# Cross-attention and a routed feed-forward on one core: the latents' products and the gate weights take other places in the loop over groups

## The chip, the core and the metric

One core of a Trainium2 chip runs the whole program. The metric is the device time of one execution in microseconds; lower is better. A trace of one profiled execution shows what each engine did: PE (TensorE) multiplies and transposes into PSUM, DVE (VectorE) and ACT (ScalarE) read PSUM and work elementwise, POOL (GpSimd) does small work and indirect DMAs, and SP issues the plain DMAs.

## What is computed

The reference, cut to what matters (32 sequences of 128 tokens, model width 512):

```python
kv_c = kv @ W_kvc                        # latents of the context, 512 -> 128
q_c  = q @ W_dq                          # q = layernorm(x), 512 -> 192
q_nope, q_rope = q_c @ W_uq, rope(q_c @ W_qr)       # 16 heads
k_nope, v, k_rope = kv_c @ W_uk, kv_c @ W_uv, rope(kv_c @ W_kr)
scores = (q_nope . k_nope + q_rope . k_rope) * scale, masked by seg_id
x = x + (softmax(scores) @ v) @ W_o
logits = layernorm(x) @ w_gate           # 8 experts
top_logits, top_idx = top_k(logits, 2); weights = softmax(top_logits)
x = x + sum_k weights_k * ( silu(x' wi_0[e_k]) * (x' wi_1[e_k]) ) wo[e_k]   # x' = layernorm(x)
```

## The kernel before

**Stages.** A prologue folds the weights: W_uk is absorbed into the queries (A0, A1), and W_uv with W_o becomes Bo. Then a hardware loop runs over groups of two sequences (256 tokens): 15 of the 16 groups go through the loop, and the last group runs as straight code behind it. The loop is software pipelined: one turn does the attention of group g and, where `more` is true, also makes the queries, latents and keys of group g+1. Behind the groups lies the feed-forward stage with indirect DMAs (gather rows, multiply with the weights of an expert, add rows to the output).

**Precision.** Products run as three matmuls (the helper `three`, lines 629 to 631): high part by high part, high by low, low by high. Each result in PSUM is therefore drained twice: ACT writes the high part (`hi`, line 1019) and DVE the low part by subtraction (`lo`, line 1261). A PSUM bank is free when DVE's read is done.

**Order.** All order is written out by hand, one function `group` per engine; each engine runs its queue in order and waits on semaphores. Scores of the 16 heads stand in four fixed banks (0 to 3), the output projection in bank 4. Everything else in the loop takes turns in three banks, 5, 6 and 7. The table `BODY_NAMES` is the list of these results in PE's order, and a result's place in it gives its bank: it takes the bank of the result three places ahead, and PE must wait until that one is drained. The names: `pt` + sequence + quarter are transposed probabilities (4 transposes each, line 763), `pv` the sums with the latents (function `sums`, three 512-column matmuls), `qr` the rotary queries (5 matmuls), `qt` their transposes (line 682, after POOL has added the two rotated halves in `rotc`), `kv` the latents (12 matmuls of 256 columns, function `latents`), `kvc` the keys, `qa0` to `qa7` the absorbed queries (two heads each, 10 matmuls of 256 columns), `xt` and `lg` the router's input and logits, `rk` the ranks of tokens in their expert's list.

**The two places.** The first is in the second sequence of the group. PE does `pt11` (second sequence, second quarter), the latents `kv`, the sums `pv10`, `pt12`, the transposes `qt00`, the rotary queries `qr01`, the sums `pv11`. ACT drains `kv` twice (kvT, line 1076, and kvT_hi, line 1077); DVE subtracts kvT_lo (line 1392). The second is at the end of a turn. DVE's `choose` finds each token's two experts from the logits, sends the difference of the two logits (`gap`) to ACT for the exponential (`egap`, function `gate`, line 1092, behind ACT's part of `qa4`), and ends with den = 1 + egap (line 1454) and its reciprocal (line 1455), the gate weights. Behind `choose` in DVE's queue stand the low parts of `qa4` and `qa5`, then `place`, which turns ranks into list slots. PE does `qa4`, `qa5`, `rk`, `qa6`, `qa7`.

Of the kernel before, what the change touches and what calls it, by code (L numbers as in the profile page):

```python
# [114 lines left out]
class Splits:  # L115
# [12 lines left out]

BODY_NAMES = """pt00 pt01 pv00 pt02 pv01  pt03  pv02 qc pv03 pt10 qr00 pt11 kv pv10 pt12 qt00
    qr01 pv11 pt13 pv12 qr10 qt01 pv13 kvc qr11 qt10 xt0 krt qt11 qa0 qa1 qa2 xt1 qa3 lg qa4 qa5 rk
    qa6 qa7""".split()
OWN_KINDS = ("pt", "pv", "xt", "lg", "rk")
# [31 lines left out]
def xattn_moe_program(nc, x, x_t, ctx, itok, W_kvc, W_dq, W_up, W_qr, W_kr, W_o,  # L166
# [5 lines left out]
    with top:  # L172
# [453 lines left out]
        def _(pe):  # L626
# [77 lines left out]
            def latents(u, r, gn, t_hi=aT_hi, t_lo=aT_lo):  # L704

                pe.wait_ge(ctx_split, gn + 1)
                o = wait_free(pe, u, "kv", r)
                for c in range(DC):
                    ins = three(o[:, 0:GT], wkvc_hi[:, c, :], wkvc_lo[:, c, :], t_hi[:, c, :], t_lo[:, c, :],
                                c == 0, c == DC - 1)  # L710
                fill(u, "kv", ins)
# [105 lines left out]
            def group(u, r, g, more):  # L817

                scores(g, 0, 0)
                scores(g, 0, 1)  # L820
                scores(g, 0, 2)
                scores(g, 0, 3)
                probs_turn(u, r, g, 0, 0)
                scores(g, 1, 0)
                probs_turn(u, r, g, 0, 1)
                sums(u, r, 0, 0)
                scores(g, 1, 1)
                probs_turn(u, r, g, 0, 2)
                sums(u, r, 0, 1)
                project(u, r, g, 0, 0)  # L830
                probs_turn(u, r, g, 0, 3)
                scores(g, 1, 2)
                sums(u, r, 0, 2)
                project(u, r, g, 0, 1)
                if more:
                    queries(u, r, g + 1)
                sums(u, r, 0, 3)
                project(u, r, g, 0, 2)
                scores(g, 1, 3)
                probs_turn(u, r, g, 1, 0)  # L840
                project(u, r, g, 0, 3)
                if more:
                    rotary(u, r, 0, 0)
                probs_turn(u, r, g, 1, 1)
                if more:
                    latents(u, r, g + 1)
                sums(u, r, 1, 0)
                probs_turn(u, r, g, 1, 2)
                if more:
                    rotary_turn(u, r, g + 1, 0, 0)  # L850
                    rotary(u, r, 0, 1)
                sums(u, r, 1, 1)
                project(u, r, g, 1, 0)
                probs_turn(u, r, g, 1, 3)
                sums(u, r, 1, 2)
                project(u, r, g, 1, 1)
                if more:
                    rotary(u, r, 1, 0)
                    rotary_turn(u, r, g + 1, 0, 1)
                sums(u, r, 1, 3)  # L860
                project(u, r, g, 1, 2)
                if more:
                    keys(u, r)
                    rotary(u, r, 1, 1)
                    rotary_turn(u, r, g + 1, 1, 0)
                project(u, r, g, 1, 3)
                turn_out(u, r, g, 0)
                if more:
                    keys_turn(u, r, g + 1)
                    rotary_turn(u, r, g + 1, 1, 1)  # L870
                    for i in range(3):
                        absorbed(u, r, i)
                turn_out(u, r, g, 1)
                if more:
                    absorbed(u, r, 3)
                logits(u, r)
                if more:
                    absorbed(u, r, 4)
                    absorbed(u, r, 5)
                count_ranks(u, r, g)  # L880
                if more:
                    absorbed(u, r, 6)
                    absorbed(u, r, 7)


            u = U_PRO
# [128 lines left out]
        def _(act):  # L1015
# [83 lines left out]
            def group(u, r, g, more):  # L1099
                exps(g, 0, 0)  # L1100
                exps(g, 0, 1)
                turned(u, r, "pt00")
                exps(g, 0, 2)
                turned(u, r, "pt01", "pv00")
                exps(g, 0, 3)
                turned(u, r, "pt02")
                exps(g, 1, 0)
                turned(u, r, "pv01")
                if more:
                    rows(g + 1, g)  # L1110
                turned(u, r, "pt03")
                turned(u, r, "pv02")
                exps(g, 1, 1)
                if not more:
                    split(0)
                exps(g, 1, 2)
                if more:
                    q_high(u, r)
                turned(u, r, "pv03")
                if more:  # L1120
                    context(u, r, g + 1)
                turned(u, r, "pt10")
                exps(g, 1, 3)
                turned(u, r, "pt11")
                if more:
                    latents(u, r)
                turned(u, r, "pv10", "pt12")
                if more:
                    rotary(u, r, 0, 0)
                if not more:  # L1130
                    split(1)
                turned(u, r, "pv11", "pt13", "pv12")
                if more:
                    rotary(u, r, 0, 1)
                turned(u, r, "pv13")
                if more:
                    hi(u, "kvc", r, flat(kv_hi[:, :, :]), 0, GT)
                    rotary(u, r, 1, 0)
                if not more:
                    split(2)  # L1140
                turned_out(u, r, 0, g + 1 + more)
                if more:
                    keys_turned(u, r)
                    rotary(u, r, 1, 1)
                    for i in range(3):
                        absorbed(u, r, i)
                turned_out(u, r, 1, g + 1 + more)
                if more:
                    absorbed(u, r, 3)
                    absorbed(u, r, 4)  # L1150
                gate(g)
                if more:
                    for i in range(5, 8):
                        absorbed(u, r, i)

            u = U_PRO
# [99 lines left out]
        def _(dve):  # L1256
# [174 lines left out]
            def choose(u, r, g):  # L1431

                n = [0, 6]
                o = wait_filled(dve, u, "lg", r)
                k = bank_of(u, "lg")
                dve.tensor_copy(flat(lgs[:, :, :]), o[:, 0:GB * E]).then_inc(drained[k], 1)
                hold(dve, drained[k], u.before("lg", r)[1] + 1)
                dve.max(top8[:, 0, :], lgs[:, 0, :])
                step(n, logit_step, dve.max(top8[:, 1, :], lgs[:, 1, :]), g)
                dve.nop(nofuse=True)  # L1440
                dve.max_index(idx8[:, 0, :], top8[:, 0, :], lgs[:, 0, :])
                step(n, logit_step, dve.max_index(idx8[:, 1, :], top8[:, 1, :], lgs[:, 1, :]), g)
                dve.tensor_tensor(gap[:, :], top8[:, :, 1], top8[:, :, 0], ALU.subtract).then_inc(gap_ready, 1)
                step(n, logit_step, dve.tensor_copy(idxf[:, :, :], idx8[:, :, 0:2]), g)
                iota = cst[:, C_IOTA8:C_IOTA8 + E].unsqueeze(1).to_broadcast([P, 4, E])
                step(n, logit_step, dve.tensor_tensor(
                    chosen[:, :, :, :].rearrange("p s k e -> p (s k) e"), iota,
                    idxf[:, :, :].rearrange("p s k -> p (s k)").unsqueeze(2).to_broadcast([P, 4, E]),
                    ALU.is_equal), g)
                dve.tensor_tensor(both[:, :, :], chosen[:, :, 0, :], chosen[:, :, 1, :], ALU.add)\  # L1450
                    .then_inc(both_ready, 1)

                dve.wait_ge(egap_ready, g + 1)
                step(n, logit_step, dve.tensor_scalar(den[:, :], egap[:, :], 1.0, None, ALU.add), g)
                step(n, logit_step, dve.reciprocal(gates[:, :, 0], den[:, :]), g)
                assert n[0] == n[1]
# [63 lines left out]
            def group(hs, u, r, g, more):  # L1520
# [33 lines left out]
                if more:  # L1554
                    rotary(u, r, g + 1, 0, 0)
                quarters(hs, u, r, "pt11")
                if more:
                    latents_low(hs, u, r)
                residual(g, 0)
                quarters(hs, u, r, "pv10")  # L1560
                if not more:
                    split(1)
                quarters(hs, u, r, "pt12")
                normalise(g, 1, 3)
                if more:
                    rotary_low(hs, u, r, 0, 0)
# [27 lines left out]
                choose(u, r, g)  # L1594
                if more:
                    absorbed(hs, u, r, 4)
                    absorbed(hs, u, r, 5)
                place(u, r, g)
                if more:
# [390 lines left out]
```

## Time and profile before

| | us |
|---|---|
| median of 3 runs | 1663.15 |
| the runs | 1663.15, 1669.02, 1662.5 |
| profiled execution | 1669.09 |
| its span, first to last instruction | 1667.1 |
| busy over the span: PE | 1559.7 (94%) |
| DVE | 1166.1 (70%) |
| ACT | 754.5 (45%) |
| POOL | 507.9 (30%) |

The profile reads the engines' busy time over the span; an engine's idle time is put down to the instruction that ended it. Matmuls overlap in the trace, since a following one starts before the modelled end of the one ahead, so PE's real pace is read from start to start. All times of rows are microseconds from the span's start.

### The profile page before, as it was taken

To read this page: it belongs to the slowest core of one execution; us is meant where nothing else is said; L and a number is where in the kernel's file an instruction comes from. 1 tells how busy PE (TensorE), PEld (TensorE's weight loads), DVE (VectorE), ACT (ScalarE), POOL (GpSimd) and SP (SyncE) were. 2 spreads that over 40 slices of the span, in tenths; PEclk is the share of its full clock that TensorE was granted. 3 is DMA by queue.
4 is the path that set the end of the run, shared out by engine and by line. 5 is a ranking of instruction groups with operands and counts; after the bars stand their busy time and mean duration, and the time that the engine had idled before them with its cause. 6 is when DMAs were issued, how large, how long until landed. Compare 5 with 4: busy or idle time off the path is not lost.

```text
span 1667.1 us, 32626 instructions
## 1 busy us (share of the span) xinstructions
PE 1559.7 (94%) x9600; PEld 1362.0 (82%) x9601; DVE 1166.1 (70%) x2417; ACT 754.5 (45%) x2001; POOL 507.9 (30%) x656
## 2 busy tenths in 40 slices
PE   6899999999999999999999999999984999999994
PEld 5789898988989898988989898888963878778883
DVE  5767677777768677777777677776765856656663
ACT  3555353535445353535445453535442544444442
POOL 2112121122212111221212111221204667766674
PEclk8999999999999999999999999999995999999997
DMA  8111111110111111010111011010305655556654
GB/s 318 33 39 39 44 57 38 38 50 32 44 44 41 41 50 50 25 50 31 44 44 57 31 44 50 32 44 28 99 26 193 168 101 101 102 102 110 113 101 76
DMA packets 71465, 113.76 MB, mean 68 GB/s; under 512 B 8336, under 2 KB 34192, under 8 KB 71440
## 3 DMA queue, kind: packets, MB, share of 16 engines
q1 hardware_dynamic: 52512, 73.79, 12.8%
q0 software_dynamic: 18928, 39.66, 12.8%
q8 instruction: 12, 0.20, 0.0%
q14 instruction: 13, 0.11, 0.0%
HBM read 76.92 MB, written 36.50 MB: 68 GB/s over the span
## 4 chain that ended last, share of the span: by engine, by line
PE 79%; issue 6%; DMA 4%; DVE 4%; ACT 2%; POOLq 2%; POOL 2%; DVEq 0%; SPq 0%; ACTq 0%
PE bank L629 22%; PE bank L630 21%; PE bank L631 21%; PE bank L763 3%; DMA rows_out<-ysb,ids 3%; PE bank L801 2%; PE bank L693 1%; PE bank L694 1%; PE bank L957 1%; PE bank L673 1%; DMA xg<-xn_rows,idg 1%; PE bank L672 1%; PE bank L792 1%; PE bank L682 1%; DVE tT_lo L1261 1%
## 5 line engine op out<-in xcount | busy, mean ns | idle before, releaser
L1019 ACT ACTIVATE tT_hi<-bank 128x512 fp32r<-128x512 f32 x256 | 151.0, 596 | 233.6 <-PE bank L763 161.0
L1035 ACT ACTIVATE probs<-probs,negmax 128x128 f32<-128x128 f32 x512 | 199.8, 392 | 98.2 <-DVE negmax L1301 96.7
L1838 POOL TENSOR_TENSOR rotc<-rotc,rots 128x256 f32<-128x256 f32 x64 | 47.2, 737 | 590.1 <-DVE rots L1346 590.1
L1261 DVE TENSOR_TENSOR tT_lo<-bank,tT_hi 128x512 fp32r<-128x512 f32 x256 | 174.0, 686 | 55.9 <-ACT tT_hi L1019 53.6
L629 PE MATMUL bank<-Bo_hi,tT_hi 128*128 128x512 f32 x512 | 205.0, 400 | 0.2 <-DVE tT_lo L1261 0.2
L630 PE MATMUL bank<-Bo_lo,tT_hi 128*128 128x512 f32 x512 | 202.3, 395 | 0.0
L631 PE MATMUL bank<-Bo_hi,tT_lo 128*128 128x512 f32 x512 | 202.1, 395 | 0.0
L1930 POOL DMA_INDIRECT rows_out<-ysb,ids x72 | 124.7, 1732 | 87.9 <-DVE ysb L1766 36.4
L630 PE MATMUL bank<-kvT_lo,q_abs 128*128 128x128 f32 x512 | 141.5, 276 | 0.0
L631 PE MATMUL bank<-kvT_hi,q_abs 128*128 128x128 f32 x512 | 140.7, 275 | 0.0
L1296 DVE SCALAR_TENSOR_TENSOR probs<-bank,rstd,outside 128x512 f32<-128x512 f32 x128 | 95.5, 746 | 60.1 <-PE bank L631 60.1
L1019 ACT ACTIVATE q_abs<-bank 128x512 fp32r<-128x512 f32 x128 | 76.6, 599 | 123.4 <-PE bank L694 123.4
L1850 POOL DMA_INDIRECT lists<-entry,slot x64 | 64.1, 1001 | 219.7 <-DVE tokid L1488 190.9
L629 PE MATMUL bank<-kvT_hi,q_abs 128*128 128x128 f32 x512 | 126.8, 248 | 0.0
L629 PE MATMUL bank<-wi,xgT_hi 128*128 x288 | 117.6, 408 | 1.4 <-issue 1.4
L631 PEld LDWEIGHTS bank<-Bo_hi,tT_lo 128*128 128x128 f32 x512 | 96.0, 188 | 23.3
L629 PEld LDWEIGHTS bank<-Bo_hi,tT_hi 128*128 128x128 f32 x512 | 96.1, 188 | 22.7 <-DVE tT_lo L1261 0.6
L630 PEld LDWEIGHTS bank<-Bo_lo,tT_hi 128*128 128x128 f32 x512 | 96.2, 188 | 21.7
L631 PE MATMUL bank<-wi,xgT_lo 128*128 x288 | 113.9, 395 | 0.0
L630 PE MATMUL bank<-wi,xgT_hi 128*128 x288 | 113.7, 395 | 0.0
L1261 DVE TENSOR_TENSOR q_abs<-bank,q_abs 128x512 fp32r<-128x512 f32 x128 | 87.1, 691 | 33.8 <-ACT q_abs L1019 31.8
L1754 DVE TENSOR_TENSOR wo_lo<-wos,wo_hi 128x1024 fp32r<-128x1024 f32 x72 | 85.0, 1222 | 20.1 <-ACT wo_hi L1228 20.1
(246 smaller groups left out, 4482.5 us busy)
## 6 DMA issues: line engine op xcount, KB each, us to landing
xn<-x_t SPq DMA_DIRECT2D x16, 512.0 KB, 3.4
xin<-x SPq DMA_DIRECT2D x16, 512.0 KB, 4.2
x<-x SPq DMA_DIRECT2D x32, 256.0 KB, 2.6
rows_out<-x SPq DMA_DIRECT2D x32, 256.0 KB, 2.0
xn_rows<-xn SPq DMA_DIRECT2D x32, 256.0 KB, 2.0
wi<-L_ffn_wi SPq DMA_DIRECT2D x16, 512.0 KB, 4.5
xn<-ctx SPq DMA_DIRECT2D x15, 512.0 KB, 3.4
up_r<-W_up SPq DMA_DIRECT2D x4, 1024.0 KB, 13.5
```

Of the source, the lines that this page charges most:

```text
L629: pe.matmul(o, l_hi, r_hi, start=start, stop=False, skip_group_check=True)
L630: pe.matmul(o, l_hi, r_lo, start=False, stop=False, skip_group_check=True)
L631: return pe.matmul(o, l_lo, r_hi, start=False, stop=stop, skip_group_check=True)
L763: ins = pe.transpose(o[:, j * L:(j + 1) * L], probs[:, c * HQ + j, :], ident)
L1019: act.activation(dst, o[:, n0:n1], ACT.Copy).then_inc(hi_done, 1)
L1035: ins = act.activation(probs[:, h, :], probs[:, h, :], ACT.Exp, bias=negmax[:, h:h + 1], accum_out=rowsum[:, h:h + 1])
L1261: ins = dve.tensor_tensor(dst, o[p0:p1, n0:n1], hi_part.bitcast(F32), ALU.subtract)
L1296: dve.scalar_tensor_tensor(out=probs[:, hs, :], in0=S_BANK[c][:, :].rearrange("p (h k) -> p h k", h=HQ), scalar=rstd1[:, bass.ds(g * GB + ...
L1754: dve.tensor_tensor(wo_lo[s][:, :], wos[:, bass.ds(ex * WO, WO)], wo_hi[s][:, :].bitcast(F32), ALU.subtract).then_inc(wo_split[s], 1)
L1838: pool.tensor_tensor(c_[:, :, 0:h], c_[:, :, 0:h], s_[:, :, h:R], ALU.subtract).then_inc(rot_done, 1)
L1850: pool.indirect_dma_start(lists, bass.IndirectOffsetOnAxis(ap=slot[:, j:j + 1], axis=0), entry[:, j, :], None).then_inc(list_st, 16)
L1930: pool.indirect_dma_start(out, bass.IndirectOffsetOnAxis(ap=ids[s][k][:, 0:1], axis=0), ysb[s][k][:, :], None, compute_op=ALU.add).then_in ...
```

## The change

Two moves inside the loop; no instruction is added or taken away on PE, DVE, POOL or SP.

1. The latents `kv` move behind `pt12`: on PE from between `pt11` and `pv10` to between `pt12` and `qt00`, on ACT and DVE behind their halves of `pt12`. In `BODY_NAMES` the name moves likewise, so `pv10`, `pt12` and `kv` exchange banks: `pv10` now follows `pt10` in its bank, `pt12` follows `qr00`, `kv` follows `pt11`, `qt00` follows `pv10`, `qr01` follows `pt12`, `pv11` follows `kv`.
2. The last two steps of `choose` (den and the reciprocal, with the wait for ACT's exponential) become a function `weigh`, which DVE runs behind the low part of `qa4`.

```diff
-BODY_NAMES = """pt00 pt01 pv00 pt02 pv01  pt03  pv02 qc pv03 pt10 qr00 pt11 kv pv10 pt12 qt00
+BODY_NAMES = """pt00 pt01 pv00 pt02 pv01  pt03  pv02 qc pv03 pt10 qr00 pt11 pv10 pt12 kv qt00
...
                 probs_turn(u, r, g, 1, 1)
-                if more:
-                    latents(u, r, g + 1)
                 sums(u, r, 1, 0)
                 probs_turn(u, r, g, 1, 2)
                 if more:
+                    latents(u, r, g + 1)
                     rotary_turn(u, r, g + 1, 0, 0)
...
                 turned(u, r, "pt11")
+                turned(u, r, "pv10", "pt12")
                 if more:
                     latents(u, r)
-                turned(u, r, "pv10", "pt12")
-                if more:
                     rotary(u, r, 0, 0)
...
                     .then_inc(both_ready, 1)
-
+                assert n[0] == 4
+
+            def weigh(g):
+
+                n = [4, 6]
                 dve.wait_ge(egap_ready, g + 1)
...
                 quarters(hs, u, r, "pt11")
-                if more:
-                    latents_low(hs, u, r)
                 residual(g, 0)
                 quarters(hs, u, r, "pv10")
                 if not more:
                     split(1)
                 quarters(hs, u, r, "pt12")
+                if more:
+                    latents_low(hs, u, r)
                 normalise(g, 1, 3)
...
                     absorbed(hs, u, r, 4)
+                weigh(g)
+                if more:
                     absorbed(hs, u, r, 5)
```

PE's queue from `pt11` to `qr01` before, with the bank that each result takes and the semaphore that it waits for (`drained7` counts DVE's reads of bank 7):

```order
L763 MATMUL bank6<-cst,probs 128x128 [waits norm_done]
...
L629 MATMUL bank7<-q_abs0,wkvc_hi 128x256 [waits drained7]
...
L629 MATMUL bank5<-tT_hi0,kv_hi 128x512 [waits drained5]
...
L761 REGISTER_ALU [waits drained6]
L763 MATMUL bank6<-cst,probs 128x128 [waits norm_done]
...
L680 ISA [waits drained7]
L682 MATMUL bank7<-cst,rotc0 128x128 [waits rot_done]
...
L629 MATMUL bank5<-wqr0_hi,q_hi 128x512 [waits drained5]
```

The same stretch of PE's queue now (here the first row is `pt11`, the two matmuls on line 629 that follow are the sums `pv10` and, behind `pt12`, the latents):

```order
L763 MATMUL bank6<-cst,probs 128x128 [waits norm_done]
...
L629 MATMUL bank7<-tT_hi0,kv_hi 128x512 [waits drained7]
...
L761 REGISTER_ALU [waits drained5]
L763 MATMUL bank5<-cst,probs 128x128 [waits norm_done]
L629 MATMUL bank6<-q_abs0,wkvc_hi 128x256 [waits drained6,ctx_split]
...
L680 ISA [waits drained7]
L682 MATMUL bank7<-cst,rotc0 128x128 [waits rot_done]
...
L629 MATMUL bank5<-wqr0_hi,q_hi 128x512 [waits drained5]
```

The latents left the place between `pt11` and the sums, and `pt12` now takes bank 5, behind the rotary queries `qr00`.

DVE's queue in the same stretch before, from the rotary product (rots) on; x20 is the residual sum of the first sequence, tT_lo the low parts of the quarters:

```order
L1346 TENSOR_TENSOR rots<-bank5,cst 128x512 [waits rot_done]
...
L1261 TENSOR_TENSOR tT_lo1<-bank6,tT_hi1 128x512 [waits hi_done]
...
L1392 SCALAR_TENSOR_TENSOR kvT_lo<-bank7,kvT_hi 128x256 [waits hi_done]
L1411 ISA [waits wo_done]
L1412 TENSOR_TENSOR x20<-bank4,x20 128x512 [waits xres_in0]
...
L1261 TENSOR_TENSOR tT_lo2<-bank5,tT_hi2 128x512 [waits hi_done]
```

And now (line numbers are two lower there):

```order
L1344 TENSOR_TENSOR rots<-bank5,cst 128x512 [waits rot_done]
...
L1259 TENSOR_TENSOR tT_lo1<-bank6,tT_hi1 128x512 [waits hi_done]
L1409 ISA [waits wo_done]
L1410 TENSOR_TENSOR x20<-bank4,x20 128x512 [waits xres_in0]
...
L1259 TENSOR_TENSOR tT_lo2<-bank7,tT_hi2 128x512 [waits hi_done]
...
L1259 TENSOR_TENSOR tT_lo0<-bank5,tT_hi0 128x512 [waits hi_done]
```

The residual sum and the low parts of `pv10` and `pt12` go ahead of kvT_lo, which follows behind the last row.

DVE's queue at the end of a turn before (q_abs2 is the low part of `qa4`):

```order
L1446 TENSOR_TENSOR chosen<-cst,idxf 128x32 [waits logit_step]
...
L1450 TENSOR_TENSOR both<-chosen 128x16 [waits logit_step]
L1454 TENSOR_SCALAR den<-egap 128x2 [waits egap_ready]
...
L1455 RECIPROCAL gates<-den 128x2 [waits logit_step]
...
L1261 TENSOR_TENSOR q_abs2<-bank6,q_abs2 128x512 [waits hi_done]
```

And now:

```order
L1444 TENSOR_TENSOR chosen<-cst,idxf 128x32 [waits logit_step]
...
L1448 TENSOR_TENSOR both<-chosen 128x16 [waits logit_step]
...
L1259 TENSOR_TENSOR q_abs2<-bank6,q_abs2 128x512 [waits hi_done]
L1456 TENSOR_SCALAR den<-egap 128x2 [waits egap_ready]
...
L1457 RECIPROCAL gates<-den 128x2 [waits logit_step]
```

The low part of `qa4` went ahead of the wait for ACT's exponential.

## Rows read from the trace of the kernel before

**Rows 1.** Busy time by stretch: one loop turn, and the feed-forward stage; then PEclk, DMA

```profile
441.82:516.19 74.37, 72.90 (x488) 65.19 (x486) 54.84 (x123) 34.61 (x103) 15.27 (x21) 1.00 0.13 42
...
1250.56:1667.00 416.44, 360.26 (x1741) 296.87 (x1741) 258.40 (x420) 174.47 (x296) 258.86 (x301) 0.92 0.57 117
```

**Rows 2.** Waits of PE in the loop, 70 to 1186 us: total, times, longest

```profile
PE bank L629 <- DVE q_abs L1261: 9.5, 14, 0.7
PE bank L629 <- DVE tT_lo L1261: 6.8, 15, 0.5
PE bank L682 <- DVE kvT_lo L1392: 2.5, 15, 0.2
```

**Rows 3.** Timeline of PE, end of a turn: start, duration, instruction, idle before

```profile
516.30 0.17 PE L813 MATMUL bank<-both,ones 128*128 128x8 bf16 x1
517.14 0.39 PE L629 MATMUL bank<-q_hi,A_hi 128*128 128x256 f32 x1 [0.68 <-DVE q_abs L1261]
...
518.44 0.28 PE L629 MATMUL bank<-q_hi,A_hi 128*128 128x256 f32 x1
```

**Rows 4.** Timeline of DVE, the same end of a turn

```profile
515.91 0.17 DVE L1454 TENSOR_SCALAR den<-egap 128x2 f32<-128x2 f32 x1 [0.30 <-ACT egap L1092]
...
516.40 0.69 DVE L1261 TENSOR_TENSOR q_abs<-bank,q_abs 128x512 fp32r<-128x512 f32 x1
```

**Rows 5.** Timeline of ACT, the same end of a turn: qa4, the exponential, qa5

```profile
515.18 0.60 ACT L1019 ACTIVATE q_abs<-bank 128x512 fp32r<-128x512 f32 x1 [2.45 <-PE bank L694]
515.68 0.20 ACT L1092 ACTIVATE egap<-gap 128x2 f32<-128x2 f32 x1
516.38 0.60 ACT L1019 ACTIVATE q_abs<-bank 128x512 fp32r<-128x512 f32 x1 [0.51 <-PE bank L694]
```

**Rows 6.** Timeline of PE, next turn: kv, pv10, pt12, qt00, qr01, pv11

```profile
556.43 0.36 PE L629 MATMUL bank<-q_abs,wkvc_hi 128*128 128x256 f32 x1
...
557.91 0.39 PE L629 MATMUL bank<-tT_hi,kv_hi 128*128 128x512 f32 x1
...
558.61 0.60 PE L763 MATMUL bank<-cst,probs 128*128 128x128 f32 x4
559.38 0.65 PE L682 MATMUL bank<-cst,rotc 128*128 128x128 f32 x4 [0.17 <-DVE kvT_lo L1392]
560.48 0.50 PE L629 MATMUL bank<-wqr_hi,q_hi 128*128 128x512 f32 x1 [0.45 <-DVE tT_lo L1261]
...
561.76 0.39 PE L629 MATMUL bank<-tT_hi,kv_hi 128*128 128x512 f32 x1
```

**Rows 7.** Timeline of DVE, the same stretch

```profile
556.88 0.68 DVE L1346 TENSOR_TENSOR rots<-bank,cst 128x512 f32<-128x512 f32 x1
557.48 0.68 DVE L1261 TENSOR_TENSOR tT_lo<-bank,tT_hi 128x512 fp32r<-128x512 f32 x1
558.80 0.42 DVE L1392 SCALAR_TENSOR_TENSOR kvT_lo<-bank,kvT_hi 128x256 fp32r<-128x256 f32 x1 [0.65 <-ACT kvT_hi L1077]
559.15 0.68 DVE L1412 TENSOR_TENSOR x<-bank,x 128x512 f32<-128x512 f32 x1
559.74 1.28 DVE L1261 TENSOR_TENSOR tT_lo<-bank,tT_hi 128x512 fp32r<-128x512 f32 x2
560.94 0.17 DVE L1306 RECIPROCAL rinv<-rowsum 128x4 f32<-128x4 f32 x1
```

**Rows 8.** Timeline of ACT, the same stretch

```profile
558.11 0.39 ACT L1076 ACTIVATE kvT<-bank 128x256 f32<-128x256 f32 x1 [0.80 <-PE bank L631]
558.39 0.38 ACT L1077 ACTIVATE kvT_hi<-bank 128x256 fp32r<-128x256 f32 x1
558.81 0.60 ACT L1019 ACTIVATE tT_hi<-bank 128x512 fp32r<-128x512 f32 x1
```

**Rows 9.** Timeline of POOL, the same stretch: second half of the rotated queries

```profile
558.33 0.73 POOL L1839 TENSOR_TENSOR rotc<-rotc,rots 128x256 f32<-128x256 f32 x1
```

**Rows 10.** Timeline of DVE, head of the turn that begins behind Rows 3

```profile
522.14 0.75 DVE L1296 SCALAR_TENSOR_TENSOR probs<-bank,rstd,outside 128x512 f32<-128x512 f32 x1 [0.98 <-PE bank L631]
```

## The prediction

> **What bounds the kernel now.** I read the busy times by stretch first. One turn of the loop takes 74.37 us and PE is busy for 72.90 of them at the full granted clock (1.00, the 2.4 GHz level); DVE has 54.84, ACT 34.61 and POOL 15.27 [rows 1]. So the loop, 15 turns or 1116 us of the span, is PE's queue plus the few places where that queue stands still. Next the waits of PE in the loop: three lines carry nearly all of it, each once per turn: 9.5 us for the low part of an absorbed query, 6.8 for a low part tT_lo, 2.5 for kvT_lo [rows 2]. Their sum of 18.8 us is less than what is lost, since a wait counts there only from the modelled end of the matmul ahead. The pace from start to start shows the rest. The change touches exactly these three waits, so I then followed the queues through both places. The feed-forward stage behind the loop is left as it is; its clock averages 0.92 [rows 1], that is, parts of it run at the 1.2 GHz level.
>
> **Move 2, the end of a turn.** `qa6` takes the bank of `qa4`, so PE waits for DVE's low part of `qa4`. PE starts the last rank matmul at 516.30 and `qa6` only at 517.14, with 0.68 us of visible idle time [rows 3]. DVE was late there: it waited 0.30 us for the exponential, did den and the reciprocal, and began `qa4` at 516.40, to end at 517.09 [rows 4]. ACT's high part of `qa4`, which is all that this subtraction needs, was done at 515.18 + 0.60 = 515.78 [rows 5]. In the new order DVE starts about 0.03 behind that (the handover from ACT to DVE: kvT_hi ends at 558.77, kvT_lo starts at 558.80 [rows 7, 8]), at 515.81, ends at 516.50, and PE goes on 0.05 later at 516.55 instead of 517.14: **0.59 us** earlier. PE is ready for `qa6` at about 516.33, so 0.2 us of the wait stays.
>
> What is queued behind: den and the reciprocal now lie between `qa4` and `qa5`. From den's start to the next instruction they took 0.49 us [rows 4], so they end at about 516.95; `qa5` cannot start before ACT is done with it at 516.38 + 0.60 = 516.98 [rows 5]. They cost nothing there, with about 0.05 us to spare. `qa7` needs that `qa5`, drained at about 517.70; PE arrives 1.30 us (518.44 - 517.14 [rows 3]) behind 516.55, at 517.85. `place` starts at the same time as before, so DVE's last two low parts stay where they are while PE enters the next turn 0.59 us earlier; DVE stood idle 0.98 us there until PE's first scores [rows 10], and 0.39 stays. The move takes nothing from elsewhere. Bounds: 0.45 if each of the handovers is slower by some 0.07, 0.60 at most, as the rows of ACT set the start. I take 0.58.
>
> **Move 1, the latents.** Before, PE started `kv` at 556.43, `pv10` at 557.91, `pt12` at 558.61, `qt00` at 559.38 (0.17 us idle, for kvT_lo's bank), `qr01` at 560.48 (0.45 idle, for `pv10`'s bank) and `pv11` at 561.76 [rows 6]. So 5.33 us went from `pt11` to `pv11`. I now put the blocks in the new order.
> - `pv10` starts at 556.43, its bank is that of `pt10`, drained long before; 0.70 us (558.61 - 557.91 [rows 6]) and about 0.08 at the head bring PE to 557.20.
> - `pt12` takes the bank of `qr00`, which is free when DVE's rots ends, at 556.88 + 0.68 = 557.56 [rows 7]. **This wait is new.** PE started `qt00` 0.16 after the kvT_lo that freed its bank (559.22, 559.38 [rows 6, 7]); with that, `pt12` starts at 557.72. New stall: 0.5 us.
> - `kv` takes the bank of `pt11`, drained at 557.48 + 0.68 = 558.16 [rows 7]; four transposes take about 0.45, so PE is ready at 558.17 and starts at about 558.22. It runs 1.48 us (557.91 - 556.43 [rows 6]) to 559.70.
> - DVE does the residual sum right behind `pt11`, at 558.07, then `pv10` (558.66 to 559.34) and, ACT being done with it at about 559.0, `pt12` (559.25 to 559.93), by the durations of [rows 7], where each instruction starts some 0.07 before the end of the one ahead. `qt00` needs `pv10` drained and POOL's rotation, which ends at 558.33 + 0.73 = 559.06 [rows 9] and does not move, as DVE's rots doesn't. So `qt00` starts at 559.70 without a wait, and `qr01` 0.45 later at 560.15, 0.2 us after `pt12` was drained. Five matmuls at some 0.23 bring PE to `pv11` at 561.31.
> - `pv11` now takes the bank of `kv`. The last latent matmul ends at about 559.86, ACT's two copies take 0.28 to the second's start and 0.38 more [rows 8], to 560.55; kvT_lo runs 560.58 to 561.00 [rows 7]. PE could start at 561.06 and comes at 561.31: no wait, 0.25 to spare.
>
> So `pv11` starts at 561.31 in place of 561.76: 0.45 us. The two old waits are hidden and a new one of 0.5 us is paid. DVE waits for ACT's kvT_hi as it did before (0.65 us idle [rows 7]), now with `normalise` of the last quarter right behind; that one starts at 560.92, against 560.94 before [rows 7], so DVE's work behind is not later while PE is earlier. Bounds: 0.20 if the small margins (0.05 to 0.25) are each missed by a handover as slow as 0.16, 0.50 if `pt12` starts as fast behind rots as `qa6` did behind DVE (0.05). I take 0.40, nearer the rows.
>
> **The sum.** 0.58 + 0.40 = 0.98 us a turn, times 15 = 14.7 us; with the bounds 9.8 to 16.5. The last group has no latents and no absorbed queries, so its order is the old one, and nothing else moves. The profiled execution took 1669.09 us for a span of 1667.1; it would become 1654.4. That execution stands 0.36% above the median of the runs, 1663.15, which scales to **1648.5**.
>
> **Rivals.** (A) Only move 2 pays. Three banks serve the whole chain, and the new wait of `pt12` for rots may be as long as the two that go: it is so if `pt12` starts 0.4 us later than I put it, as when DVE's rotary products come later in its queue, or if `qt00` and `qr01` still wait. Then 15 x 0.58 = 8.7 us, 1654.5. For it: the three margins of move 1 are each under 0.3 us. Against: all were taken from ends in the rows. The Trainium skill ("Perfetto Trace Analysis", Optimization Strategy) says that the same gap repeating on the engine that should be saturated can mean too few PSUM buffers; by that rule another order would only move the gap, which is this rival. The trace agrees so far as all three waits end with a read of a bank, 14 or 15 times each [rows 2], but PE could fill one of them with 1.48 us of other work, which a pure lack of banks would not allow.
>
> (B) Little is gained: PE's gain is given back where DVE is late in the next turn. The cover there is the 0.98 us at the turn's head [rows 10]; the gain of both moves is of the same size. Only what goes beyond the cover is lost, so at worst the turn gains some 0.3 us: 4.5 us, 1658.7. Against: move 1 lies in the middle of a turn, where DVE follows PE and not the other way round.
>
> (C) Slower. Move 1 makes one chain: `qr00`, two products on DVE, `pt12`, the latents, two copies on ACT, kvT_lo, `pv11`. It decides once it ends later than PE arrives, 0.25 us beyond my steps, and from there each 0.1 us costs 1.5 us. To eat all of the gain it must be 0.25 + 0.98 = 1.23 us late; at 1.9 late the kernel loses 0.67 us a turn, 10 us, about 1673. Against: its longest part is 1.48 us of matmuls at a steady clock, and the others are under 0.7 each in every row.
>
> (D) The moves have no effect, since DVE's wait for the exponential or PE's bank waits stay as they are: not so by the order of the queues shown above; 1663.
>
> **How the numbers follow.** Both moves pay (gain 9.8 to 16.5): 0.70. A: 0.17. B and D together: 0.09. C: 0.04. Some 0.5%, 8.3 us, is what a measurement of this kernel can tell from no change. All of the first case and half of A lie beyond it: faster 0.78; the other half of A, B and D: same 0.18; slower 0.04. The four executions before lie at two levels some 6 us apart (1662.5, 1663.15; 1669.02, 1669.09), and nothing in the change acts on that, so a median may fall 6 us higher. The range runs from 1645, a little under the lowest sum (1646.6), to 1657, which takes in A and most of that spread.
>
> **What would show it.** Right: turns of about 73.4 us; the wait for kvT_lo at `qt00` gone, that for tT_lo at `qr01` gone; a new wait of the `pt12` transposes for rots, some 0.3 us of it visible; the wait of `qa6` down from 0.68 to 0.1 or less; den starting behind `qa4`. Wrong: turns above 73.8 us, a wait for kvT_lo at `pv11`, or for `qa5` at `qa7`, or DVE without idle time at a turn's head.

## The result, and the profile after

| | before | changed |
|---|---|---|
| median, first comparison | 1664.74 us (4 runs) | 1644.39 us (4 runs, 1642.21 to 1655.95) |
| ratio, 95% interval | | 0.9889 [0.9856, 0.9921] |
| median, second comparison (another set of runs) | 1665.23 us (15 runs, 1661.29 to 1672.65) | 1650.17 us (9 runs, 1647.06 to 1663.33) |
| ratio, 95% interval | | 0.9919 [0.9893, 0.9945] |
| span of the profiled execution | 1667.1 us | 1640.5 us |
| one loop turn | 74.37 us | 73.43 us |

The kernel is faster, by 20.4 us in the first comparison and by 15.1 in the second (medians), some 1%; both intervals lie below 1. The ratios are not the quotients of the medians, which are 0.9878 and 0.9910. The loop accounts for 15 times 0.94, that is 14.1 us, in this pair of profiles; the rest is taken up below.

The busy times by stretch of the changed kernel: one loop turn, then the feed-forward stage (columns as in [rows 1]).

```profile
437.41:510.84 73.43, 72.84 (x487) 65.12 (x486) 54.74 (x123) 34.53 (x103) 15.27 (x21) 1.00 0.12 42
1236.09:1640.50 404.41, 353.79 (x1741) 292.03 (x1741) 258.85 (x420) 174.39 (x296) 253.50 (x301) 0.94 0.61 120
```

PE's busy time in a turn is what it was (72.84 against 72.90 [rows 1]); the turn is shorter because PE stands still less. The waits of PE in the loop of the changed kernel, for [rows 2]:

```profile
PE bank L763 <- DVE rots L1344: 4.7, 15, 0.3
PE bank L629 <- DVE Bo_lo L1259: 1.9, 1, 1.9
```

All three old lines are gone, and a new one has come: the transposes `pt12` wait for DVE's rots, 0.31 us in each of the 15 turns. (The second line is a single wait ahead of the first turn.)

PE's timeline in the changed kernel, at the end of a turn and in the next one (for [rows 3] and [rows 6]); the blocks from 550.49 on are `pv10`, `pt12`, `kv`, `qt00`, `qr01`, `pv11`:

```profile
510.96 0.17 PE L813 MATMUL bank<-both,ones 128*128 128x8 bf16 x1
511.22 0.39 PE L629 MATMUL bank<-q_hi,A_hi 128*128 128x256 f32 x1
...
550.49 0.48 PE L629 MATMUL bank<-tT_hi,kv_hi 128*128 128x512 f32 x1
...
551.05 0.40 PE L631 MATMUL bank<-tT_hi,kv_lo 128*128 128x512 f32 x1
551.76 0.65 PE L763 MATMUL bank<-cst,probs 128*128 128x128 f32 x4 [0.31 <-DVE rots L1344]
552.37 0.36 PE L629 MATMUL bank<-q_abs,wkvc_hi 128*128 128x256 f32 x1
...
553.86 0.60 PE L682 MATMUL bank<-cst,rotc 128*128 128x128 f32 x4
554.22 0.47 PE L629 MATMUL bank<-wqr_hi,q_hi 128*128 128x512 f32 x1
...
555.47 0.39 PE L629 MATMUL bank<-tT_hi,kv_hi 128*128 128x512 f32 x1
```

`qa6` starts 0.26 us behind the last rank matmul, where it was 0.84. From `pv10`'s place to `pv11` it is 4.98 us, where it was 5.33 from `kv`'s. Neither `qt00` nor `qr01` waits.

DVE's timeline in the changed kernel, the same two places and the head of the turn between them (for [rows 4], [rows 7] and [rows 10]):

```profile
510.47 0.69 DVE L1259 TENSOR_TENSOR q_abs<-bank,q_abs 128x512 fp32r<-128x512 f32 x1 [0.21 <-ACT q_abs L1018]
511.08 0.16 DVE L1456 TENSOR_SCALAR den<-egap 128x2 f32<-128x2 f32 x1
511.27 0.17 DVE L1457 RECIPROCAL gates<-den 128x2 f32<-128x2 f32 x1
511.67 0.69 DVE L1259 TENSOR_TENSOR q_abs<-bank,q_abs 128x512 fp32r<-128x512 f32 x1 [0.23 <-ACT q_abs L1018]
...
516.21 0.75 DVE L1294 SCALAR_TENSOR_TENSOR probs<-bank,rstd,outside 128x512 f32<-128x512 f32 x1 [0.47 <-PE bank L631]
...
550.95 0.68 DVE L1344 TENSOR_TENSOR rots<-bank,cst 128x512 f32<-128x512 f32 x1
551.54 0.68 DVE L1259 TENSOR_TENSOR tT_lo<-bank,tT_hi 128x512 fp32r<-128x512 f32 x1
...
554.75 0.42 DVE L1390 SCALAR_TENSOR_TENSOR kvT_lo<-bank,kvT_hi 128x256 fp32r<-128x256 f32 x1 [0.73 <-ACT kvT_hi L1076]
```

ACT's parts of `qa4` and `qa5` at the end of the same turn (for [rows 5]):

```profile
509.84 0.60 ACT L1018 ACTIVATE q_abs<-bank 128x512 fp32r<-128x512 f32 x1 [2.45 <-PE bank L694]
...
511.04 0.60 ACT L1018 ACTIVATE q_abs<-bank 128x512 fp32r<-128x512 f32 x1 [0.51 <-PE bank L694]
```

What ends DVE's wait ahead of `qa4` is now ACT's `qa4` itself; den and the reciprocal fill time in which DVE would have waited for ACT's `qa5` (0.23 us of that wait is left). At the head of the turn DVE still waits 0.47 us for PE, where it was 0.98. rots ends at 551.63 and `pt12` starts at 551.76; kvT_lo ends at 555.17, 0.30 us ahead of `pv11`.

A second new wait is not in the list. `kv` takes the bank of `pt11`, which is free when DVE's tT_lo ends, at 551.54 + 0.68 = 552.22. The timeline of PE's weight loads (PEld) has `pt12` and `kv`:

```profile
551.75 0.42 PEld L763 LDWEIGHTS bank<-cst,probs 128*128 128x128 f32 x4 [0.75 <-issue]
552.34 0.19 PEld L629 LDWEIGHTS bank<-q_abs,wkvc_hi 128*128 128x128 f32 x1 [0.17 <-issue]
```

The load for `pt12` stands 0.12 us behind the end of rots (551.63), and the load for `kv` stands 0.12 us behind the end of that tT_lo, with 0.17 us idle ahead of it. `kv` itself starts 0.61 us behind the first transpose of `pt12`. Four transposes behind a wait do not need so long by themselves: in the feed-forward stage of the same profile, at the same granted clock of 1.00, the next matmul follows after 0.41 us.

```profile
1295.56 0.66 PE L956 MATMUL bank<-cst,xg 128*128 128x128 f32 x4 [0.15 <-DMA xg<-xn_rows,idg]
1295.97 0.47 PE L629 MATMUL bank<-wo_hi,iT_hi 128*128 128x512 f32 x1
```

So about 0.2 us at `kv` is read here as a wait for `pt11`'s bank. The view of PE's waits counts idle time only from the modelled end of the transposes, 551.76 + 0.65 = 552.41, which lies behind `kv`'s start.

### The profile page after: what moved, and what is told of

The parts are those of the page before. It is cut to its first block, busy times and chain, and to the rows that moved or that the text cites. A ratio compares the mean times of both kernels' runs of the same rounds, so it can differ in the third digit from the quotient of the medians.

```text
span 1640.5 us, 32641 instructions
## 1 busy us (share of the span) xinstructions
PE 1552.2 (95%) x9600; PEld 1356.0 (83%) x9601; DVE 1165.5 (71%) x2417; ACT 753.0 (46%) x2001; POOL 502.4 (31%) x656
## 4 chain that ended last, share of the span: by engine, by line
PE 80%; issue 5%; DVE 4%; DMA 3%; POOLq 2%; POOL 2%; ACT 2%; DVEq 0%; ACTq 0%; SPq 0%
PE bank L629 22%; PE bank L630 21%; PE bank L631 21%; PE bank L763 4%; DMA rows_out<-ysb,ids 2%; PE bank L801 2%; PE bank L694 1%; PE bank L693 1%; PE bank L682 1%; PE bank L956 1%; DMA xg<-xn_rows,idg 1%; PE bank L673 1%; PE bank L672 1%; PE bank L792 1%; POOLq L1898 1%
```

## The experiments

Turns are read in each profile from the first rank matmul's weight load, which comes once a turn: the time from the first to the last of its 15 starts, divided by 14. The two edits of DVE's order, the edit of ACT's order and the repeat of the kernel before ran once each (1654.29, 1661.44, 1655.81 and 1660.98 us), so only their profiles are used.

**The latents alone.** From the changed kernel, `weigh` back into `choose`:

```diff
-                assert n[0] == 4
-
-            def weigh(g):
-
-                n = [4, 6]
                 dve.wait_ge(egap_ready, g + 1)
...
-                weigh(g)
-                if more:
                     absorbed(hs, u, r, 5)
```

> Only the latents move (weights of the gates stay inside choose). If the two moves pay independently and as the rows of the changed kernel show, a loop turn takes 74.37 - 0.36 = 74.0 us: the new wait of the pt12 transposes for rots (0.31 us visible, 15 times) is there, the waits of qt00 and qr01 are gone, and qa6 still waits 0.68 us; in all about 5.5 us less than before. If the latents' move pays nothing by itself (rival A), turns stay at 74.3 to 74.4 us.

Waits of PE in the loop (14 times in the first line, as the view ends ahead of the last turn's), and the weight load:

```profile
PE bank L629 <- DVE q_abs L1259: 9.5, 14, 0.7
PE bank L763 <- DVE rots L1344: 4.7, 15, 0.3
```

```profile
L809 PEld LDWEIGHTS bank<-both,tri x15: 96/96/96, 146.0 to 1182.0; 128*128 128x128 bf16 x15
```

A turn takes (1182.0 - 146.0) / 14 = 74.00 us, 0.37 less than before. Median 1655.98 us (5 runs), ratio 0.9943 [0.9918, 0.9968]. The move pays by itself, at the price of the new wait for rots.

**The gate weights alone.** The kernel before, with the last two hunks of the diff only:

```diff
+            def weigh(g):
...
                     absorbed(hs, u, r, 4)
+                weigh(g)
+                if more:
                     absorbed(hs, u, r, 5)
```

> Only the gate weights move behind the low part of qa4. If the moves are independent, a loop turn takes 74.37 - 0.59 = 73.8 us, qa6 waits 0.1 us, and the waits of qt00 (0.17) and qr01 (0.45) stay as before; about 9 us less in all. If DVE being late in the next turn gave part back (rival B), turns stay above 74.0 us and DVE has no idle time left at a turn's head.

```profile
PE bank L629 <- DVE tT_lo L1261: 6.8, 15, 0.5
PE bank L682 <- DVE kvT_lo L1392: 2.5, 15, 0.2
```

```profile
L809 PEld LDWEIGHTS bank<-both,tri x15: 96/96/96, 152.2 to 1184.9; 128*128 128x128 bf16 x15
```

A turn takes 73.76 us, 0.61 less than before; the wait for the absorbed query is gone from the list and the other two stand as they were. Median 1653.06 us (6 runs), ratio 0.9918 [0.9891, 0.9945]. With 0.37 for the other move the two add up to 0.98, and both together give 0.94 to 0.99: they do not get in each other's way, and rival B has nothing left to explain. The medians gained 9.3 and 12.2 us, which add up to more than the 15.1 of both; they hold what lies outside the loop too, so the turns are the better measure.

**What lies behind the loop.** The changed kernel once more, and the kernel before once more, each without an edit.

> The changed kernel once more, for what lies behind the loop. In its first profile the stretch behind the loop was 12 us shorter than in the profile of the kernel before, though no instruction there was changed. If that is a matter of single executions (how long the gathers take and when the clock falls to its lower level), the loop turns are 73.43 us again, the stretch behind the loop differs from the first profile by several us, and the median gain over the rounds is about 14 to 15 us. If the change itself shortens that stretch, it is 404 us again and the gain is 20 us or more.

> The kernel before once more, for what lies behind the loop: 416.5 us in its first profile, against 404 and 411 us in the two profiles of the changed kernel. If that stretch differs from execution to execution, its length lies within 404 to 417 us and is not 416.5 us again to the tenth, while a loop turn is 74.37 us as before. If the change shortened it, it is again above 413 us.

Weight load of the changed kernel again, and of the kernel before again:

```profile
L809 PEld LDWEIGHTS bank<-both,tri x15: 96/96/96, 146.3 to 1173.9; 128*128 128x128 bf16 x15
```

```profile
L809 PEld LDWEIGHTS bank<-both,tri x15: 96/96/96, 146.0 to 1187.4; 128*128 128x128 bf16 x15
```

Feed-forward stage of the two, by the same cut:

```profile
1238.05:1649.00 410.95, 355.38 (x1741) 294.37 (x1741) 258.69 (x420) 173.87 (x296) 258.73 (x301) 0.93 0.60 118
```

```profile
1252.34:1658.40 406.06, 352.47 (x1741) 292.18 (x1741) 258.55 (x420) 173.21 (x296) 255.52 (x301) 0.94 0.61 120
```

The turns repeat within 0.03 us: 73.40 and 74.39 us, 0.99 apart, or 14.8 us in 15 turns. The stretch behind the loop does not: 416.4 and 406.1 us before, 404.4 and 411.0 after, with the same instructions. The shorter ones have the higher mean clock (0.94 against 0.92). The other profiles say the same: from the last rank matmul of the loop to the end of the span the kernel before takes 481.5 and 471.0 us, the changed kernel 468.8 and 475.1, and the changed kernel with kvT_lo behind the scaling (below) 479.3. So the 12 us by which that stretch was shorter in the first pair of profiles are a matter of the single execution, and the gain that belongs to the change is the loop's. The second comparison, with more runs, agrees: 15.1 us, against 14.1 to 14.8 for the loop.

**The new wait taken away.** In the changed kernel PE does `qr00` and `pt11` ahead of the last quarter of the first sequence's projection, and the second sequence takes the three tT buffers in another order, so that `pt11` finds one that the projection doesn't read:

```diff
+def turn_at(name):
+    i = TURN_AT[name[:2] + name[3]]
+    return i if name[2] == "0" else (0, 2, 1)[i]
...
-                project(u, r, g, 0, 3)
                 if more:
                     rotary(u, r, 0, 0)
                 probs_turn(u, r, g, 1, 1)
+                project(u, r, g, 0, 3)
```

> The changed kernel, and PE does the rotary queries qr00 and the transposes pt11 ahead of the last quarter of the first sequence's projection (12 matmuls, 2.8 us) in place of behind it; pt11 to pv13 take the three tT buffers in another order so that pt11 finds a free one. If the new wait of pt12 is the chain from qr00 through DVE's two products, and the wait of the latents that from pt11 through ACT and DVE, both vanish behind the projection: no wait of PE between pt11 and pv11, and a turn takes about 72.8 us, 0.6 less than the changed kernel (9 us in all). If three banks are simply too few, a wait of 0.3 to 0.5 us comes up at another result and turns stay near 73.4 us.

```profile
L815 PEld LDWEIGHTS bank<-both,tri x15: 96/96/96, 144.9 to 1162.7; 128*128 128x128 bf16 x15
```

PE's timeline of that kernel, from the last matmul of `pv10` through `pt12` to `kv`:

```profile
548.62 0.40 PE L637 MATMUL bank<-tT_hi,kv_lo 128*128 128x512 f32 x1
548.85 0.60 PE L769 MATMUL bank<-cst,probs 128*128 128x128 f32 x4
549.21 0.36 PE L635 MATMUL bank<-q_abs,wkvc_hi 128*128 128x256 f32 x1
```

A turn takes 72.70 us, and the view of PE's waits over the loop (150 to 1160 us) has no line at all. Median 1640.12 us (6 runs), ratio 0.9856 [0.9829, 0.9884] to the kernel before: faster than both kernels, by 10 us than the changed one in the same comparison. `pt12` starts 0.23 us behind the last matmul of `pv10`, where it was 0.71, and `kv` 0.36 us behind `pt12`, where it was 0.61. These are 0.48 and 0.25 us, together the 0.73 by which the turn is shorter than the changed kernel's 73.43; the listed wait for rots alone would not give it. With the same three banks no wait is listed any more: what cost time was how late the result three places ahead was made and drained.

**The margin of the new chain.** Two edits of DVE's order in the changed kernel. The first puts the scaling of the last quarter ahead of kvT_lo:

```diff
-                if more:
-                    latents_low(hs, u, r)
                 normalise(g, 1, 3)
+                if more:
+                    latents_low(hs, u, r)
```

> The changed kernel, and DVE does the last quarter's reciprocal and scaling ahead of kvT_lo in place of behind it. In the changed kernel DVE stands 0.73 us idle ahead of kvT_lo, as it waits for ACT's kvT_hi; the two instructions take about 0.85 us, so kvT_lo starts about 0.1 us later and its end keeps some 0.1 us of the 0.22 us by which it is ahead of pv11's first matmul. If the chain from the latents to pv11 has that margin, the turn stays at 73.4 us; if it is already the bound (rival C), the turn grows by 0.1 us or more.

```profile
L809 PEld LDWEIGHTS bank<-both,tri x15: 96/96/96, 145.6 to 1173.2; 128*128 128x128 bf16 x15
```

A turn takes 73.40 us, the same. But kvT_lo did not move: the scaling fitted into DVE's idle time, and kvT_lo starts 2.99 us behind the start of `pt12`, as in the changed kernel (551.76 to 554.75).

```profile
553.51 0.65 PE L763 MATMUL bank<-cst,probs 128*128 128x128 f32 x4 [0.31 <-DVE rots L1344]
...
556.50 0.42 DVE L1390 SCALAR_TENSOR_TENSOR kvT_lo<-bank,kvT_hi 128x256 fp32r<-128x256 f32 x1
```

So this edit leaves the margin untried; it shows only that the scaling costs nothing there. The second puts kvT_lo behind the low part of `qt00` too:

```diff
-                if more:
-                    latents_low(hs, u, r)
                 normalise(g, 1, 3)
                 if more:
                     rotary_low(hs, u, r, 0, 0)
+                    latents_low(hs, u, r)
```

> The changed kernel, and kvT_lo stands behind the scaling and behind the low part of qt00 on DVE: about 1.5 us of work ahead of it in place of none, of which 0.73 us fits into the idle time. kvT_lo then ends about 0.9 us later than in the changed kernel, 0.22 us of which is margin. If the bank that pv11 shares with the latents is the gate of rival C, PE waits for kvT_lo ahead of pv11 and the turn grows by 0.6 to 0.8 us, to 74.0 to 74.2 us, which eats most of the gain; if PE had other slack there, the turn stays near 73.4 us.

Waits of PE, the timeline of PE and DVE from `pt12` to `pv11`, and the weight load of that kernel:

```profile
PE bank L629 <- DVE kvT_lo L1390: 12.0, 15, 0.8
PE bank L763 <- DVE rots L1344: 4.7, 15, 0.3
```

```profile
560.09 0.65 PE L763 MATMUL bank<-cst,probs 128*128 128x128 f32 x4 [0.31 <-DVE rots L1344]
...
563.58 0.69 DVE L1386 TENSOR_TENSOR qr_lo<-bank,qr_hi 128x512 fp32r<-128x512 f32 x1 [0.41 <-ACT qr_hi L1052]
564.19 0.41 DVE L1390 SCALAR_TENSOR_TENSOR kvT_lo<-bank,kvT_hi 128x256 fp32r<-128x256 f32 x1
...
564.75 0.47 PE L629 MATMUL bank<-tT_hi,kv_hi 128*128 128x512 f32 x1 [0.81 <-DVE kvT_lo L1390]
```

```profile
L809 PEld LDWEIGHTS bank<-both,tri x15: 96/96/96, 146.9 to 1189.4; 128*128 128x128 bf16 x15
```

A turn takes 74.46 us, 1.03 more than the changed kernel and 0.09 more than before the change. This is the gate that rival C named. kvT_lo ends 4.51 us behind the start of `pt12`, where it was 3.41: 1.10 us later, not the 0.9 expected, as the low part of `qt00` had to wait 0.41 us for ACT's high part, which I had not counted, and kvT_lo stood behind that as well. `pv11` follows 0.15 us behind kvT_lo's end. So of the 0.30 us that lie between the two in the changed kernel only about 0.15 were margin, and not the 0.22 of the expectation, and `pv11` is 0.95 us later.

**The other cure for `qa6`.** The kernel before, and only ACT's exponential goes ahead of its part of `qa4`:

```diff
                     absorbed(u, r, 3)
-                    absorbed(u, r, 4)
                 gate(g)
                 if more:
-                    for i in range(5, 8):
+                    for i in range(4, 8):
                         absorbed(u, r, i)
```

> The kernel before, and only ACT's order differs: the exponential of the gap goes ahead of ACT's high part of qa4. DVE keeps den and the reciprocal inside choose. If qa6's wait came from DVE standing behind an exponential that itself stood behind ACT's 0.6 us of qa4, DVE goes on to qa4 at once: qa4's high part ends about 0.1 us later than before, its low part starts about 0.3 us earlier, and a turn takes about 74.0 us (0.3 to 0.4 less than before), less than the split's 0.59. If the wait came from DVE's own two instructions, the turn stays at 74.3 us.

```profile
PE bank L629 <- DVE tT_lo L1260: 6.8, 15, 0.5
PE bank L629 <- DVE q_abs L1260: 3.9, 14, 0.3
PE bank L682 <- DVE kvT_lo L1391: 2.5, 15, 0.2
```

```profile
L809 PEld LDWEIGHTS bank<-both,tri x15: 96/96/96, 146.1 to 1181.6; 128*128 128x128 bf16 x15
```

A turn takes 73.96 us, 0.41 less than before, and `qa6` still waits 0.28 us of visible idle time. So the order of the exponential on ACT was most of the old wait, and the split, which takes DVE's own two steps out of the way too, is worth 0.2 us more.

## Why the prediction was right or wrong

- **Move 2** was put at 0.59 us by its steps and 0.58 in the sum; alone it gave 0.61. DVE's `qa4` began 0.03 behind the end of ACT's (510.44 to 510.47), den and the reciprocal ended (511.44) before ACT was done with `qa5` (511.64), and no wait of `qa7` is listed. DVE's idle time at the turn's head fell to 0.47, put at 0.39.
- **Move 1** was put at 0.45 by its steps and 0.40 in the sum; alone it gave 0.37. Which of the listed waits go and which one comes was right, and the time of the new one too (`pt12` starts 1.27 us behind `pv10`, put at 1.29). The term that was mis-sized is the step to `kv`. The prediction has the bank of `pt11` free at 558.16, PE ready at 558.17 and `kv` at 558.22, so next to no wait there: 0.50 us behind `pt12`. It took 0.61 (551.76 to 552.37), and `kv` starts 0.15 us behind the end of `pt11`'s drain, where 0.06 was put. That this is a wait for the bank, and not the pace of the transposes, is read from the times above and fits what came back when both results were made earlier (0.48 and 0.25 us); the profile names no releaser for it. The later blocks together cost what was assumed: `kv` to `pv11` took 3.10 us against 3.09.
- **The sum** for the loop was 14.7 us and the profiles show 14.1 (14.8 in the second pair: 15 times 74.39 - 73.40).
- **The median** was forecast at 1648.5 us in a range from 1645 to 1657. The first comparison gave 1644.39, 0.6 us below that range; the second 1650.17, inside it. The step that failed is the last one, on the spread: I took two levels 6 us apart, seen in four executions, as something that could only add to the time, and set the low end a little under the lowest sum. The 15 later runs of the kernel before fill the space between the levels (1661.29 to 1672.65, with 1664.45 and 1665.82 among them). The stretch behind the loop moves both ways, from 404 to 416 us in four profiles, and the changed kernel's runs lie between 1642.2 and 1663.3. The low end should have been several us lower. With runs so far apart, that the second median lies 1.7 us from the forecast is in part luck.
- **Rival A** did not come about: move 1 alone gave 0.37 us a turn, and with `qr00` and `pt11` earlier the same three banks give a loop without a line in the view of waits. It had a part in it that was right: some of the old gap only moved, to the 0.48 us ahead of `pt12` and the 0.25 ahead of `kv`. The Trainium skill ("Perfetto Trace Analysis", Optimization Strategy) says that a repeating gap can mean too few PSUM buffers. The traces do not bear that out here: the gap was one of order. **Rival C** named the right gate, 0.30 us from kvT_lo's end to `pv11` where 0.31 was computed (561.00 to 561.31). Of these about 0.15 were to spare, put at 0.25; a delay of 1.10 us in that chain ate the whole gain, put at 1.23, as the edit with the late kvT_lo showed.

## What to carry to other kernels

Where results take turns in a few banks, look at which result stands one round ahead of a waiting one: moving independent work into the hole changes the pairing of all results in between, and each new pair has to be followed through the engines that drain it. A list of waits that starts from modelled ends can miss one, so read the pace from start to start too. An in-order queue that ends one job with a wait for another engine should let the next job's work go first if that is what the bottleneck waits for. When two parts of a change are put at tenths of a microsecond per turn, read the turn from the trace, since the total moves more from run to run than they give.

## What the hardware showed that was not expected

The loop repeats to 0.03 us a turn from execution to execution, while the feed-forward stage with the same instructions took 404.4, 406.1, 411.0 and 416.4 us in four of them, with a mean granted clock from 0.94 down to 0.92. In that stage PE's waits for gathered rows differ between executions, but only from 27.5 to 30.3 us in all, so they do not make up the 12 us by themselves; the two executions with the longer waits are those with the lower clock. What causes the difference was not tested. The stretch ahead of the loop varies too: the first rank matmul of the loop starts between 143.7 and 152.2 us in the ten profiles.
